# A layer boundary rewritten: last slot in another order, two fp4 blocks decoded together, norms and late quantisations reordered

### What does this kernel compute?

```python
x = x + tanh(g_xattn[0]) * attention(layernorm(x), ctx, ctx)
# MXFP8: blocks of 32 along the last axis, scale = max|block| / 448, values rounded to e4m3
gate, up = mx(layernorm(x)) @ mx(gate_w).T, mx(layernorm(x)) @ mx(up_w).T
x = x + tanh(g_ffn[0]) * (mx(silu(gate) * up) @ mx(down_w).T)      # inner size 2048
y = layernorm(x) + summary              # summary: one row per batch row, from ctx alone
x = x + tanh(g_xattn[1]) * (layernorm(y) * gamma + beta)
# FP4 weights (4-bit codes, a scale per group of 128 inputs), inner size 1408 = 11 blocks of 128
h = silu(layernorm(x) @ Wg.T) * (layernorm(x) @ Wu.T)
y = h @ Wd.T
x = x + tanh(g_ffn[1]) * y / sqrt(mean(y * y) + 1e-6)
```

### What was edited?

Each engine's list of operations around the boundary is put in another order; no operation is added or dropped. VectorE: the last slot is written out, with the late h's low parts and rounding in another order; both fp4 blocks 0 and 1 are decoded ahead of the second late h; `times_gamma(0)`, `add_mixed(0)` and `x3_low(0)` change places; `x3_low(2)` goes to the head of step 2. GpSimd: `fp4_low(1)` goes ahead of the second late h. ScalarE: the first late h's absolute values come ahead of the last weight tile's high part, fp4 highs are reordered, `x3_high(2)` goes to the end of step 1. TensorE: `turn3(1)` goes behind all of the last `down`, `turn3(2)` from the middle of step 2 to the end of step 1, and `down3(0)` from the middle of step 2's products to behind them.

```diff
--- before.py
+++ after.py
@@ -773,9 +773,8 @@
                 for body in end.get(s, ()):
                     body()
 
-            for s in range(T0):
+            for s in range(T0 - 1):
                 slot(s)
-
 
             def quantise(q):
 
@@ -791,28 +790,34 @@
                 norm_stats(q, k)
                 norm_mean_var(q, k)
 
+            hidden(LATE[0])
+            maxima(hidden_of[0])
+            low(turned_in[T0 - 1][0])
+            scales_of(hidden_of[0])
+            inverses(hidden_of[0])
             scaled_values(hidden_of[0])
+            for n in turned_in[T0 - 1][1:]:
+                low(n)
+            round_(hidden_of[0])
             low(last_w)
-            round_(hidden_of[0])
             gated_affine()
             decode(0)
+            decode(1)
             quantise(1)
             round_(hidden_of[1])
-            decode(1)
             add_y(final_sum[0])
             statistics(0, 0)
             add_summary(0)
             statistics(0, 1)
+            times_gamma(0)
             quantise(2)
-            times_gamma(0)
+            add_mixed(0)
             round_(hidden_of[2])
-            add_mixed(0)
             statistics(0, 2)
             add_y(final_sum[1])
             statistics(1, 0)
             codes(2)
             quantise(3)
-            x3_low(0)
             add_summary(1)
             round_(hidden_of[3])
             statistics(1, 1)
@@ -821,6 +826,7 @@
             times_gamma(1)
             add_mixed(1)
             statistics(1, 2)
+            x3_low(0)
             low(hidden_of[3])
             add_summary(2)
             statistics(2, 1)
@@ -832,7 +838,8 @@
                     1: [lambda: times_gamma(3)]}
             beside = {
                 1: [lambda: add_mixed(3), lambda: statistics(3, 2), lambda: fp4_value(HB - 1)],
-                2: [lambda: x3_low(2), lambda: x3_low(3)]}
+                2: [lambda: x3_low(3)]}
+            early[2] = [lambda: x3_low(2)]
             for i in range(NSTEP + 1):
                 for body in early.get(i, ()):
                     body()
@@ -970,11 +977,11 @@
                 add_y(y_at[T0 - 1])
             back(hidden_of[0])
             fp4_low(0)
+            fp4_low(1)
             back(hidden_of[1])
             rstd_of(0, 0)
             shift_x(0)
             rstd_of(0, 1)
-            fp4_low(1)
             back(hidden_of[2])
             rstd_of(0, 2)
             rstd_of(1, 0)
@@ -1193,16 +1200,16 @@
 
             for s in range(T0):
                 slot(s)
+            absolute(hidden_of[0])
             high(last_w)
-            absolute(hidden_of[0])
             rounder(hidden_of[0])
             silu(LATE[1])
-            fp4_codes(0)
+            fp4_high(0)
+            fp4_codes(1)
             high(hidden_of[0])
-            fp4_value_high(0)
+            fp4_value_high(1)
             absolute(hidden_of[1])
             rounder(hidden_of[1])
-            fp4_high(1)
             silu(LATE[2])
             high(hidden_of[1])
             absolute(hidden_of[2])
@@ -1217,8 +1224,8 @@
             high(hidden_of[3])
             normed3(1)
             x3_high(1)
-            amid = {1: [lambda: normed3(2)], 2: [lambda: x3_high(2), lambda: normed3(3)]}
-            beside = {2: [lambda: x3_high(3), lambda: fp4_value_high(HB - 1)]}
+            amid = {1: [lambda: normed3(2)], 2: [lambda: normed3(3)]}
+            beside = {1: [lambda: x3_high(2)], 2: [lambda: x3_high(3), lambda: fp4_value_high(HB - 1)]}
             for i in range(NSTEP + 1):
                 if i < NSTEP:
                     first_scaled(i)
@@ -1507,22 +1514,16 @@
             turn3(0)
             down(LATE[2])
             turn_item(hidden_of[3])
-            down(LATE[3], (0, 1))
+            down(LATE[3])
             turn3(1)
-            down(LATE[3], (2, 3))
             for i in range(NSTEP + 2):
                 if i < NSTEP:
                     products(i, (0, 1, 2, 3))
-                if i == HB - 1:
+                if i < NSTEP:
+                    products(i, (4, 5, 6, 7))
+                if i == HB - 2:
                     turn3(2)
-                    down3(i - 2, 0)
-                if i < NSTEP:
-                    products(i, (4, 5, 6))
-                if i == HB - 1:
-                    down3(i - 2, 1)
-                if i < NSTEP:
-                    products(i, (7,))
-                if i > HB:
+                if i == HB - 1 or i > HB:
                     down3(i - 2, 0)
                     down3(i - 2, 1)
                 if i == HB - 1:
```

### Where does the old version spend its time?

How to read it: one execution, slowest core, us unless ns; L and a number is a source line. 1 busy time by engine, 2 the same in 40 slices (tenths; PEclk the granted TensorE clock), 3 DMA queues, 4 the chain that set the end, 5 groups by cost and what they waited for, 6 DMA issues and landing times. The chain is left out here.

```text
span 371.8 us, 5049 instructions; the slowest of 8 cores (365.2 to 371.8 us)
## 1 busy us (share of the span) xinstructions
PE 319.1 (86%) x1430; PEld 244.6 (66%) x1430; DVE 317.9 (85%) x647; ACT 229.5 (62%) x409; POOL 224.6 (60%) x244
## 2 busy tenths in 40 slices
PE   1779868899599999999999998987377799999983
PEld 0667646765477777777777776765265677687862
DVE  2879997779989999999999987889859699999873
ACT  2697865565567777787767874324223468677732
POOL 3766936646678887888877984454635311434343
PEclk9988995679899999999999999999876899999998
DMA  5992221100123722132221100110000102321003
GB/s 161 285 313 100 70 62 28 31 29 28 43 72 86 244 58 76 65 87 61 70 69 58 30 0 0 38 36 2 0 2 0 35 1 57 51 62 47 0 0 115
DMA packets 15188, 23.89 MB, mean 64 GB/s; under 512 B 2101, under 2 KB 5941, under 8 KB 15160
## 3 DMA queue, kind: packets, MB, share of 16 engines
q1 hardware_dynamic: 15160, 23.57, 21.7%
HBM read 22.51 MB, written 1.05 MB: 63 GB/s over the span
## 5 line engine op out<-in xcount | busy, mean ns | idle before, releaser
L894 POOL TENSOR_TENSOR w_tiles<-w_tiles,rounders 128x512 f32<-128x512 f32 x48 | 55.9, 1164 | 34.1 <-ACT rounders L1077 33.8
L65 PE MATMUL bank<-mx_weights_hi,xT_hi 128*128 128x512 f32 x128 | 55.5, 434 | 0.0
L896 POOL TENSOR_TENSOR w_tiles<-w_tiles,mx_scales 128x512 f32<-128x512 f32 x48 | 50.4, 1049 | 3.8
L65 PE MATMUL bank<-mx_weights_lo,xT_hi 128*128 128x512 f32 x128 | 52.0, 406 | 0.0
L65 PE MATMUL bank<-mx_weights_hi,xT_lo 128*128 128x512 f32 x128 | 51.8, 405 | 0.0
L1077 ACT ACTIVATE rounders<-w_tiles 128x512 bf16<-128x512 f32 x48 | 30.2, 630 | 24.4 <-DVE w_tiles L575 24.4
L1072 ACT ACTIVATE rounders<-bank 128x512 bf16<-128x512 f32 x68 | 40.2, 591 | 7.3 <-DVE bank L569 7.2
L65 PE MATMUL bank<-mx_weights_hi,hT_hi 128*128 128x512 f32 x96 | 40.3, 420 | 4.3 <-DVE hT_lo L581 2.8
L920 POOL TENSOR_TENSOR up_sums<-up_sums,up_parts 128x512 f32<-128x512 f32 (+1 forms) x14 | 15.0, 1069 | 40.8 <-DVE fp_words L611 30.8
L1313 PE MATMUL bank<-identity,w_tiles 128*128 128x128 f32 x192 | 31.1, 287 | 9.2 <-DVE hT_lo L581 4.3
L65 PE MATMUL bank<-mx_weights_hi,hT_lo 128*128 128x512 f32 x96 | 38.4, 400 | 0.0
(11 more groups left out here) (154 smaller groups left out, 813.9 us busy)
## 6 DMA issues: line engine op xcount, KB each, us to landing
w_tiles<-in_w_tiles SPq DMA_DIRECT2D x48, 256.0 KB, 2.6
fp_words<-in_fp_packed SPq DMA_DIRECT2D x11, 192.0 KB, 2.4
fp_scales_bc<-in_fp_down_scales SPq DMA_DIRECT2D x11, 128.0 KB, 3.1
x_residual<-in_x SPq DMA_DIRECT2D x2, 512.0 KB, 6.1
ctx_tiles<-in_ctx SPq DMA_DIRECT2D x2, 512.0 KB, 9.3
ctx_transposed<-in_ctxT SPq DMA_DIRECT2D x2, 512.0 KB, 12.1
W_inT_sb<-in_W_inT SPq DMA_DIRECT2D x1, 1024.0 KB
W_outT_sb<-in_W_outT SPq DMA_DIRECT2D x1, 1024.0 KB
```

The costliest lines, as they stand in the source:

```text
L65: mm = pe.matmul(out, stationary[a], moving[b], start=first and n == 0, stop=last and n == 2)
L894: pool.tensor_tensor(v, v, A[:, n % NA], ALU.subtract).then_inc(unrounded, 1)
L896: pool.tensor_tensor(blocks, blocks, scale[:, n % NSC].unsqueeze(2).to_broadcast([P, NS, BLOCK]), ALU.mult).then_inc(dequantised, 1)
```

### What were the times without the change?

| | before |
|---|---|
| median of 3 runs, us | 371.49 |
| profiled execution, us / its span, us | 373.61 / 371.8 |
| spans of the other seven cores, us | 365.2 to 368.6 |
| granted TensorE clock, mean, slowest core / others | 0.933 / 0.943 to 0.951 |
| TensorE matmul busy | 319.1 us (86%) |
| VectorE busy | 317.9 us (85%) |
| ScalarE busy | 229.5 us (62%) |
| GpSimd busy | 224.6 us (60%) |

### What did the forecast say?

No engine alone was taken to bind between 222 and 298 us of the 371.8 us span. -0.6 + 0.5 + 1.5 - 1.2 gave about +0.2, rounded up to +0.4, stated as 371.9 us; range 368 to 375 us.

### What happened to the run time?

Slower: a run takes 1.0% more time than it did.

The changed kernel is slower by 1.0%: the ratio to the kernel before is 1.0101, 95% interval 1.0052 to 1.0149, so the loss is clear of noise, though below 2%. The forecast was 371.9 us, no change to speak of. The four times are 374.37, 375.75, 387.91 and 387.95 us; their median of 381.83 counts two runs in which two cores had a lower clock throughout, and the ratio leaves those out. The profiled execution took 374.37 us, its slowest core's span 372.6 us.

The account below looks back on a forecast made before the run.

Parts of the forecast that it names:

- Last slot: Late h rounded before the last weight tile's low half: VectorE goes on about 0.6 us sooner, nothing moves on TensorE.
- Joint decode: Decoding both fp4 blocks before hT_lo: TensorE loses 3.1 us, or about 1.6 undisturbed, near 237 us; 0.5 us left as cost.
- the absorption: TensorE's later wait of 4.49 us before the last late h's turn absorbs most of the decode's cost, leaving 0.5 us.
- x3_low(0): At the last late h, this pass leaves the way of its rounding but joins that of its low half: no net gain.
- turn3(1): Behind the last down, its high and low passes lie bare ahead of the first products: +1.5 us.
- Steps 1 and 2: down3 and turn3(2) no longer split step 2's products, x3_low(2) is early; a turn leaves step 3's way: -1.2 us.
- allowance for a lower clock: Whole change: the sum of about +0.2 us rounded up to +0.4 for new idle times that could lower the clock.

### Why was the prediction wrong?

**The cause of the outcome.** The kernel takes 3.97 us more from the first late h (the first of the four hidden tiles left behind the last slot) to the end, medians of the eight cores, because three of the moves put work ahead of something that another engine needed sooner. With those three put back together the stretch was 148.17 us against 148.18 us before and 152.15 us changed, and the ratio to the kernel before 0.9981. They are the joint decode of both fp4 blocks (1.4 us at the start of the last `down`; 2.43 us when it alone was put into the kernel before), the turn of the second normed tile behind the last `down` (0.9 us up to the first products), and the order of steps 1 and 2 (1.5 us).

**Last slot, forecast 0.6 us sooner on VectorE and nothing on TensorE: right, but summed wrongly.** With the three parts put back and this one kept, the second late h came 0.55 us sooner (11.78 us after the first, against 12.33), and the end did not move. The forecast's sum took -0.6 us for it all the same, though by its own words it moves nothing on TensorE and the decode's cost was already lessened by it.

**Joint decode, forecast a wait of 1.6 to 3 us near 237 us, of which later waits leave 0.5: this step failed, at the absorption.** The wait was 2.41 us, as forecast. But the wait of 4.49 us before the last late h's turn was no free room: it ends when that h has come over VectorE, ScalarE and GpSimd, and that moved with the h's start. The second late h came 2.47 us later than before, the third 1.92 us and the fourth 1.76 us; TensorE took the last one 1.70 us later, and the last `down` started 1.42 us later. With the joint decode alone put into the kernel before, the second came 3.02 us later and the last `down` 2.46 us. What the joint decode did was to take 3 us of VectorE work out of a gap in which VectorE would wait anyway (it now idles 2.15 us for TensorE there) and put it ahead of the second late h.

Behind the wait of 2.41 us TensorE's matmuls took 0.63 us, the low clock, where those before it took 0.39 us. The Trainium skill, page "TensorE: Matmul & The Clock Gate", section "What's actually happening", says that a gate sets the array's clock by how busy the engine has been of late; the trace agrees. But the loss does not hang on this wait and its clock. With the wait near 237 us removed by giving hT_lo first, the clock was 1.00 there, TensorE waited 2.21 us further on, and the last `down` was no sooner (47.96 us after the first late h, against 47.85). That edit also made the second late h 1.17 us later still, so it does not price the wait by itself.

**x3_low(0), forecast neutral: nothing speaks against it.** The run with the three parts put back kept this move too, and its end did not move; by itself it was not tried.

**turn3(1), forecast +1.5 us: mechanism right, size too large.** With the turn put back inside the last `down` alone, the first products came 1.2 us sooner and the end 0.8 us. Changed, the products waited 1.41 us for the turned tile's low part.

**Steps 1 and 2, forecast -1.2 us: wrong in sign, +1.5 us.** The prediction saw that `down3` and the turn lay between the products of step 2, and took that for a delay. By the two traces they ran while TensorE would have waited for VectorE's sums: 1.33 us of waiting were left there on core 7 of before, 1.74 us on core 5 of the changed kernel, and all of `down3` now follows, between the products and the next turn. With the steps' whole order put back the stretch was 150.64 us against 152.15. There are two faults, and either alone costs most of the 1.5 us. One is `x3_low(2)` on VectorE, which has no idle time just ahead of step 2's sums: with that single pass moved early in the otherwise restored steps the stretch went from 150.64 to 152.12 us. On the core laid side by side TensorE's wait grew from 1.31 to 1.93 us, and behind it the low clock made the same work 1.08 us longer. The other is the order on TensorE and ScalarE: with `x3_low(2)` alone put back only 0.41 us was regained. Whether the early turn or the late `down3` is at fault there stays open; with `down3` alone put back, and the pass and the turn still early, nothing was regained (152.17 us). The forecast's allowance for a lower clock, 0.2 us, was too small.

**The sum.** -0.6 + 0.5 + 1.5 - 1.2 should have read 0 + 1.4 + 0.9 + 1.5 = 3.8 us, where 3.97 were measured. What stays open: with the decode of block 1 alone put back apart, the last `down` came 1.36 us sooner, but the end only 0.73 us in the median of the cores. Three cores regained 1.7 us and five 0.7 us. On the three, TensorE's matmuls ahead of the last late h took 0.39 us, on the five mostly 0.63 us. Why the clock fell on some cores and not on others was not tested.

### What carries over to other kernels?

An operation that sits "in between" on an in-order engine may be filling a wait: before moving it, look for the idle time that would open where it stood and for who waits at its new place. A long wait on another engine is slack only if its end does not depend on what is delayed. Parts of a reordering need not add up: undone one by one the three gave 0.7, 0.8 and 1.5 us, together 4.0 us, so undo them together as well as apart.

### What did the runs show of the hardware?

TensorE's clock can make a short delay longer. In step 2 of the kernel before, core 0 waited 1.32 us for VectorE's sums and its matmuls then took 0.39 us; core 7, in the same execution, waited 1.33 us and its matmuls then took 0.63 us. From that product to the next `down3` it was 3.24 us on core 0 and 4.22 us on core 7: the low level cost about 1.0 us there. With `x3_low(2)` moved early on VectorE, seven of eight cores waited 1.88 to 1.93 us at this place, and all seven were at the low level behind it; that is how a pass of 0.68 us came to cost 1.48 us. The length of the wait does not decide it alone: with `down3` put back between the products, two cores kept the full clock behind waits of 1.51 and 1.62 us.

Some VectorE operations get longer while GpSimd runs one. The multiply of gamma took 0.48 us in the kernel before and 1.40 us in the changed one (first rows below, VectorE of after), where GpSimd had started the first late h's way back 0.05 us earlier (first of the second rows, GpSimd of after). A low part that reads a bank took 0.68 us beside GpSimd's operation at 236.11 (the row of 236.60 us, VectorE of after):

```profile
227.40 1.40 DVE L678 TENSOR_SCALAR gamma_bc<-gamma_bc,tanh_gates 128x512 f32<-128x512 f32 x1
228.72 1.27 DVE L679 TENSOR_SCALAR beta_bc<-beta_bc,tanh_gates 128x512 f32<-128x512 f32 x1
...
236.60 0.68 DVE L581 TENSOR_TENSOR hT_lo<-bank,hT_hi 128x512 fp32r<-128x512 f32 x1
```

```profile
227.35 1.17 POOL L901 TENSOR_TENSOR h_quantised<-h_quantised,rounders 128x512 f32<-128x512 f32 x1 [3.52 <-ACT rounders L1084]
228.59 1.11 POOL L903 TENSOR_TENSOR h_quantised<-h_quantised,mx_scales 128x512 f32<-128x512 f32 x1
...
236.11 1.26 POOL L913 TENSOR_TENSOR fp_lo<-fp_values,fp_hi 128x512 fp32r<-128x512 f32 x1 [1.29 <-ACT fp_hi L1113]
```

The Trainium skill, page "SBUF — State Buffer", section "Who interferes with whom", says that the two engines share a port pair, and that an operation which needs it waits until the other's has ended; the 1.40 and 1.27 us above agree with that. It did not change the outcome: the kernel before paid about as much on other operations, 1.15 us for a cast that takes 0.21 us in the changed kernel and 1.09 us for the magnitudes of block 0, which take 0.36 us there.
